# Normalising the chunks of a routed layer in twos, and in another order beside the expert tiles

**Trace summary.** How to read it: one execution, slowest core, us unless ns; L and a number is a source line. 1 busy time by engine, 2 the same in 40 slices (tenths; PEclk the granted TensorE clock), 3 DMA queues, 4 the chain that set the end, 5 groups by cost and what they waited for, 6 DMA issues and landing times.

```text
span 646.1 us, 13095 instructions
## 1 busy us (share of the span) xinstructions
PE 481.7 (75%) x4432; PEld 402.2 (62%) x4432; DVE 350.1 (54%) x1433; ACT 245.5 (38%) x668; POOL 212.8 (33%) x235
## 2 busy tenths in 40 slices
PE   2589899867929854066979589787998899997600
PEld 2386676336829854035966488784798877997500
DVE  4963811237884955664673567655157650238434
ACT  1424431333202100243555356354375464555402
POOL 2000000017777772041007140275072720076071
PEclk9658999985959866567898889998999899998955
DMA  8580000140000005034405246352176662585211
GB/s 238 162 262 2 1 1 1 65 196 2 4 0 4 4 2 162 2 91 130 135 25 176 83 139 197 98 173 72 35 200 193 174 183 81 166 251 158 63 49 49
DMA packets 75779, 65.05 MB, mean 101 GB/s; under 512 B 10162, under 2 KB 60603, under 8 KB 75715
## 3 DMA queue, kind: packets, MB, share of 16 engines
q1 hardware_dynamic: 52290, 47.64, 24.8%
q0 software_dynamic: 6656, 8.44, 4.8%
q10 hardware_dynamic: 16768, 8.13, 4.3%
HBM read 41.63 MB, written 22.55 MB: 99 GB/s over the span
## 4 chain that ended last, share of the span: by engine, by line
PE 49%; DVE 32%; issue 7%; ACT 5%; POOL 2%; DMA 2%; SPq 1%; POOLq 0%; ACTq 0%; DVEq 0%
PE PS L1804 8%; PE PS L1815 7%; PE PS L1787 5%; DVE oht L1131 4%; PE PS L1776 3%; DVE onehot L1151 3%; PE PS L1688 2%; PE PS L1641 2%; PE PS L1511 2%; PE PS L1559 2%; POOL yg L630 2%; DVE sh L1335 2%; DVE st L1199 2%; PE PS L1691 2%; DVE root L1217 1%
## 5 line engine op out<-in xcount | busy, mean ns | idle before, releaser
L853 ACT ACTIVATE gT<-PS,biasT 128x128 f32<-128x128 f32 x368 | 103.8, 369 | 70.2 <-PE PS L1804 69.3
L602 POOL DMA_INDIRECT gathered<-scores,idx x80 | 81.2, 1015 | 116.0 <-DMA scores<-dstage 91.9
L1804 PE MATMUL PS<-xsT,w1t 128*128 128x128 f32 x736 | 105.7, 290 | 18.3 <-issue 15.6
L1804 PEld LDWEIGHTS PS<-xsT,w1t 128*128 128x128 f32 x736 | 95.9, 204 | 23.5 <-issue 23.0
L618 POOL DMA_INDIRECT sorted<-X,pos_i x64 | 64.6, 1009 | 134.8 <-DVE pos_i L1298 115.7
L1815 PE MATMUL PS<-w,gT 128*128 x736 | 100.3, 282 | 0.7 <-ACT gT L853 0.7
L630 POOL DMA_INDIRECT yg<-result,pos_i x64 | 61.1, 955 | 114.4 <-DMA result<-yt 60.6
L1815 PEld LDWEIGHTS PS<-w,gT 128*128 128x128 f32 x736 | 93.0, 198 | 1.2 <-issue 1.1
L1325 DVE COPY yt<-PS 128x256 f32<-128x256 f32 (+1 forms) x48 | 19.8, 412 | 73.0 <-PE PS L1815 70.8
L1318 DVE COPY xsT<-PS 128x256 f32<-128x256 f32 (+1 forms) x48 | 19.3, 407 | 40.4 <-PE PS L1795 40.2
L1787 PEld LDWEIGHTS PS<-w2s,hs 128*128 128x128 f32 x256 | 32.5, 207 | 9.3 <-ACT combT L828 5.1
(11 more groups left out here) (276 smaller groups left out, 768.9 us busy)
## 6 DMA issues: line engine op xcount, KB each, us to landing
w1t<-in_L_ffn_W_dram SPq DMA_DIRECT2D x92, 256.0 KB, 2.9
xs<-sorted SPq DMA_DIRECT2D x44, 128.0 KB, 2.6
result<-yt ACTq DMA_DIRECT2D x44, 128.0 KB, 2.5
scores<-dstage SPq DMA_DIRECT2D x8, 512.0 KB, 2.6
sorted<-zeros SPq DMA_DIRECT2D x2, 1472.0 KB, 12.8
x<-in_L_attn_dense_dram SPq DMA_DIRECT2D x4, 512.0 KB, 6.5
w<-in_L_ffn_W_dram SPq DMA_DIRECT2D x8, 256.0 KB
out_dram<-fin ACTq DMA_DIRECT2D x8, 256.0 KB, 2.3
```

The costliest lines, as they stand in the source:

```text
L602: pool.indirect_dma_start(gathered[:, j:j + 1], None, table, bass.IndirectOffsetOnAxis(ap=idx[:, j:j + 1], axis=0))\
L853: i = act.activation(gT[:, n % 3, f, :], PS[:, up_bank("tile", n), f * P:(f + 1) * P], ACT.Gelu, bias=biasT[:, f, n:n + 1])
L1804: m = pe.matmul(PS[:, up_bank("tile", n), f * P:(f + 1) * P], w1t[:, n % WS, f * P:(f + 1) * P], xsT[:, g % 2, n - PAIRS[g][0], :], start= ...
```

**Timings so far.**

- median of 3 executions: 648.0 us (645.62 to 649.7)
- the profiled execution's own time: 647.81 us
- its span: 646.1 us
- PE busy: 481.7 us (75%)
- DVE busy: 350.1 us (54%)
- ACT busy: 245.5 us (38%)
- POOL busy: 212.8 us (33%)
- chain that ended last, by engine: PE 49%, DVE 32%, issue 7%, ACT 5%, POOL 2%, DMA 2%
- mean granted clock of TensorE: 0.85

**Task.**

```python
def reference(x, ...):                      # x: (4, 1024, 128) f32
    xa = attention(layernorm(x))            # Nystrom attention + graph gate, ends in:
    #   xl = alpha[:, None] * value; wei = sigmoid(-xl); sw = wei * wei
    #   xo = xl * 2 * sw + 2 * enc * (1 - sw)
    x = x + layernorm(xa)
    h = layernorm(x)
    probs = softmax(h @ gate_w.T)           # 8 experts
    top_w, sel = top_k(probs, 2); top_w /= top_w.sum()
    y = sum over the 2 chosen experts e of top_w * (gelu(h @ W1[e] + b1[e]) @ W2[e] + b2[e])
    y = y + gelu(h @ sW1 + sb1) @ sW2 + sb2
    return x + layernorm(y)                 # F = 512, D = 128
```

**Change tried.** Chunks 1 and 2, 3 and 4, and 6 and 7 share one root1 and one root2, each with 8 columns in place of 4. Before the first tile the kernel now also weighs, mixes, takes the moments of and roots chunk 2 along with chunk 1; root2 and norm2 of chunk 1 move into the tile loop. Rank and locate of part 1 stand at tiles 6 and 7 (10 and 11 before), of part 2 at T1 + 13 and T1 + 14 (T1 + 14, T1 + 15), of part 3 at T2 + 8 and T2 + 9 (T2 + 12, T2 + 13). Chunk 4 is weighed, mixed and rooted beside tiles 9 to 13, where it stood in the joint. ScalarE runs `shared_gelu(0)` ahead of `share(0)`, and `misc_copy(0)` ahead of `mix_norm(1)`; in the second joint its two `mix_norm` calls come after the gelus.

```diff
@@ -265,8 +265,8 @@
         mvx, o = at("mvx", [P, NT, 2], F32, o)
         mvf, o = at("mvf", [P, NT, 2], F32, o)
         root, o = at("root", [P, 3, NT], F32, o)
-        newton, o = at("newton", [P, 3, CH], F32, o)
-        guess, o = at("guess", [P, CH], I32, o)
+        newton, o = at("newton", [P, 3, 2 * CH], F32, o)
+        guess, o = at("guess", [P, 2 * CH], I32, o)
         shiftm, o = at("shiftm", [P, NT], F32, o)
         shiftf, o = at("shiftf", [P, NT], F32, o)
         half_alpha, o = at("half_alpha", [P, TB], F32, o)
@@ -364,43 +364,44 @@
         PAIR0 = [PAIR_OF[TILE0[p]] for p in range(NP)] + [len(PAIRS)]
 
 
-        STEPS = ("weigh", "mix", "spread1", "root1", "skip", "root2", "norm2", "turn", "logits")
+        ROOTS = ((0,), (1, 2), (3, 4), (5,), (6, 7))
+        ROOT_OF = {c: k for k, group in enumerate(ROOTS) for c in group}
         beside2 = {name: [[] for _ in range(NTOT)] for name in
-                   STEPS + ("rank", "locate", "misc", "shared", "gathered", "root3", "added", "gate", "normed", "stored")}
-
-        def chunk_at(c, steps, behind=None):
-            for name, n in zip(STEPS, steps):
-                beside2[name][n].append(c)
-            for name, n in behind if behind is not None else (("gate", max(steps[0] - 1, 0)), ("normed", steps[3] + 1)):
+                   ("weigh", "mix", "spread1", "root1", "skip", "root2", "norm2", "turn", "logits", "rank", "locate", "misc",
+                    "shared", "gathered", "root3", "added", "gate", "normed", "last_normed", "stored")}
+
+        def step_at(name, *pairs):
+            for n, c in pairs:
                 beside2[name][n].append(c)
 
         def route_at(p, steps):
             for name, n in zip(("rank", "locate", "misc"), steps):
                 beside2[name][n].append(p)
 
-        def result_at(c, steps):
-            for name, n in zip(("gathered", "root3", "added", "normed", "stored"), steps + (steps[1] + 1, steps[2] + 1)):
-                beside2[name][n].append(c if name != "normed" else -1 - c)
+        def result_at(c, n):
+            for name, k in zip(("gathered", "root3", "added", "last_normed", "stored"), (0, 1, 3, 2, 4)):
+                beside2[name][n + k].append(c)
 
         CHUNK_PART = [p for p in range(NP) for _ in chunks_of(p)]
         T1, T2, T3 = TILE0[1:NP]
         JOINTS = {T1 - 1: (1, 2), T2 - 1: (3, 4, 5)}
-        chunk_at(2, (0, 1, 2, 3, 5, 6, 7, 8, 9))
-        route_at(1, (10, 11, 12))
-        chunk_at(3, (9, 10, 11, 12) + 3 * (T1 - 1,) + (T1, T1 + 1))
-        chunk_at(4, 4 * (T1 - 1,) + tuple(T1 + k for k in (1, 2, 3, 4, 5)), behind=())
-        chunk_at(5, [T1 + k for k in (4, 5, 6, 7, 9, 10, 11, 12, 13)])
-        route_at(2, [T1 + k for k in (14, 15, 16)])
-        result_at(0, (T1 + 17, T1 + 18, T1 + 20))
-        chunk_at(6, 6 * (T2 - 1,) + (T2, T2 + 1, T2 + 2), behind=())
-        chunk_at(7, [T2 + k for k in (2, 3, 4, 5, 7, 8, 9, 10, 11)])
-        route_at(3, [T2 + k for k in (12, 13, 14)])
-        for k, n in enumerate((16, 20)):
-            result_at(1 + k, (T2 + n, T2 + n + 1, T2 + n + 3))
-        beside2["shared"][T2 + 24].append(6)
-        beside2["shared"][T2 + 27].append(7)
-        for k, n in enumerate((10, 14, 18)):
-            result_at(3 + k, (T3 + n, T3 + n + 1, T3 + n + 3))
+        step_at("skip", (0, 2), (T1 - 1, 3), (T1 - 1, 4), (T1 + 8, 5), (T2 + 1, 6), (T2 + 2, 7))
+        step_at("gate", (8, 3), (9, 4), (T1 + 2, 5))
+        step_at("weigh", (9, 3), (9, 4), (T1 + 3, 5), (T2 - 1, 6), (T2 - 1, 7))
+        step_at("mix", (10, 3), (11, 4), (T1 + 4, 5), (T2 - 1, 6), (T2 - 1, 7))
+        step_at("spread1", (12, 3), (12, 4), (T1 + 5, 5), (T2 - 1, 6), (T2 - 1, 7))
+        step_at("root1", (13, 2), (T1 + 6, 3), (T2 - 1, 4))
+        step_at("normed", (T1 + 7, 5))
+        step_at("root2", (1, 1), (T1 - 1, 2), (T1 + 9, 3), (T2 + 3, 4))
+        step_at("norm2", (2, 1), (3, 2), (T1 + 1, 3), (T1 + 2, 4), (T1 + 10, 5), (T2 + 4, 6), (T2 + 5, 7))
+        step_at("turn", (3, 1), (4, 2), (T1 + 2, 3), (T1 + 3, 4), (T1 + 11, 5), (T2 + 5, 6), (T2 + 6, 7))
+        step_at("logits", (4, 1), (5, 2), (T1 + 3, 3), (T1 + 4, 4), (T1 + 12, 5), (T2 + 6, 6), (T2 + 7, 7))
+        route_at(1, (6, 7, 8))
+        route_at(2, (T1 + 13, T1 + 14, T1 + 15))
+        route_at(3, (T2 + 8, T2 + 9, T2 + 10))
+        for c, n in enumerate((T1 + 17, T2 + 16, T2 + 20, T3 + 10, T3 + 14, T3 + 18)):
+            result_at(c, n)
+        step_at("shared", (T2 + 24, 6), (T2 + 27, 7))
 
         def downs_at(n):
 
@@ -791,7 +792,8 @@
 
                 if c == 0:
                     act.wait_ge(s["alpha_ready"], 2)
-                after(act, s["mix_stats"], c - 1)
+                if c >= 2:
+                    act.wait_ge(s["mix_stats"], ROOT_OF[c - 2] + 1)
                 for t in range(CH):
                     a = (c * CH + t) % TB
                     i = act.activation(sw[:, c % 2, t, :], value[:, (c * CH + t) * P:(c * CH + t + 1) * P], ACT.Tanh,
@@ -802,7 +804,7 @@
 
             def mix_norm(c):
 
-                act.wait_ge(s["mix_stats"], c + 1)
+                act.wait_ge(s["mix_stats"], ROOT_OF[c] + 1)
                 for t in range(CH):
                     a = c * CH + t
                     i = act.activation(yy[:, c % 2, t, :], yy[:, c % 2, t, :], ACT.Identity, bias=shiftm[:, a:a + 1],
@@ -881,10 +883,9 @@
                 for c in beside2["turn"][n]:
                     x2T_copy(c)
                 for c in beside2["normed"][n]:
-                    if c >= 0:
-                        mix_norm(c)
-                    else:
-                        last_norm(-1 - c)
+                    mix_norm(c)
+                for c in beside2["last_normed"][n]:
+                    last_norm(c)
                 for c in beside2["shared"][n]:
                     shared_gelu(c)
                     shared_copy(c)
@@ -898,35 +899,37 @@
                 act.dma_start(rows, yt[:, g % YS, 0:k, :]).then_inc(s[f"y_stored{g % YS}"], 16)
 
             gate(0)
+            gate(1)
             mix_norm(0)
+            gate(2)
             x2T_copy(0)
-            gate(1)
+            shared_gelu(0)
             share(0)
-            shared_gelu(0)
+            misc_copy(0)
             mix_norm(1)
-            misc_copy(0)
+            mix_norm(2)
             shared_copy(0)
             for n in range(NTOT):
                 tile_gelu(n)
-                if n == 0:
-                    x2T_copy(1)
                 for g in results_at(n - 1) if n - 1 not in JOINTS else []:
                     store_pair(g)
                 if n == T1 - 1:
                     shared_gelu(1)
+                    mix_norm(3)
                     shared_gelu(2)
                     shared_copy(1)
-                    gate(4)
+                    mix_norm(4)
                     shared_copy(2)
-                    mix_norm(4)
                 elif n == T2 - 1:
                     gate(6)
                     shared_gelu(3)
-                    mix_norm(6)
+                    gate(7)
                     shared_gelu(4)
                     shared_copy(3)
                     shared_gelu(5)
                     shared_copy(4)
+                    mix_norm(6)
+                    mix_norm(7)
                     shared_copy(5)
                 else:
                     beside_tiles(n)
@@ -1202,15 +1205,15 @@
                     i = dve.bn_aggr(mv[:, c * CH + t, :], st6[:, t, :])
                 ds.done(i)
 
-            def rsqrt(k, mv, c, eps):
-
-
-                cut = slice(c * CH, (c + 1) * CH)
-                v, t, u = (newton[:, i, :] for i in range(3))
+            def rsqrt(k, mv, cut, eps):
+
+                n = cut.stop - cut.start
+                v, t, u = (newton[:, i, 0:n] for i in range(3))
+                y = guess[:, 0:n]
                 r = root[:, k, cut]
                 ds.done(dve.tensor_scalar(v, mv[:, cut, 1], eps, None, ALU.add))
-                ds.done(dve.tensor_scalar(guess[:], v.bitcast(I32), 1, None, ALU.logical_shift_right))
-                ds.done(dve.tensor_scalar(r.bitcast(I32), guess[:], -1.0, float(0x5F3759DF), ALU.mult, ALU.add))
+                ds.done(dve.tensor_scalar(y, v.bitcast(I32), 1, None, ALU.logical_shift_right))
+                ds.done(dve.tensor_scalar(r.bitcast(I32), y, -1.0, float(0x5F3759DF), ALU.mult, ALU.add))
                 for _ in range(3):
                     ds.done(dve.tensor_tensor(t, r, r, ALU.mult))
                     ds.done(dve.scalar_tensor_tensor(u, t, -0.5, v, ALU.mult, ALU.mult))
@@ -1218,6 +1221,9 @@
 
             def chunk(c):
                 return slice(c * CH, (c + 1) * CH)
+
+            def chunks(g):
+                return slice(ROOTS[g][0] * CH, (ROOTS[g][-1] + 1) * CH)
 
             def weigh(c):
 
@@ -1238,9 +1244,10 @@
             def spread1(c):
                 moments(lambda t: yy[:, c % 2, t, :], mvm, c)
 
-            def root1(c):
-                rsqrt(0, mvm, c, EPS / 4)
```

(43 more changed lines are left out.)

**After the run.** The edit saved 2.9% of the run time.

| | before | after |
|---|---|---|
| median | 646.81 us (645.24 to 649.7, 4 runs) | 628.27 us (624.47 to 631.2, 4 runs) |
| ratio | | 0.9714, 95% interval 0.9678 to 0.975 |
| span of the profiled execution | 646.1 us | 629.5 us |

A forecast was written before the change was run, and what follows sets the result against it. The prediction held that VectorE's program order holds TensorE up where the change acts. Its terms, -6.5 - 3.5 - 3 + 3.5 = -9.5 us, gave 638.5 us, range 631 to 647.

The forecast's parts named there:

- The first joint: Before part 1's first tile: chunk 4 gated and rooted earlier, so about 6.5 us of TensorE's 8.37 us idle time return.
- The second joint: TensorE's 3.58 us wait for a gelu held behind chunk 6's normalisation goes with the new order: 3.5 us gained.
- The beginning: Before the first tile: tanh queued behind four gelus and chunk 2's steps, partly covered by scattered rows; first tile 3.5 us later.
- the term of 3 us for everything else: Six roots, some 14 us of VectorE, mostly beside idle time; with part 1's earlier positions, only 3 us of TensorE waits vanish.

**Why the prediction was wrong.**

The main cause of the measured 18.5 us: VectorE and ScalarE, each in its program order, had work standing directly ahead of data that TensorE waited for, and the change took it away, partly by moving it and partly by removing it. Two runs size the parts:

- Moving alone. The kernel before, with no root shared and three orders changed (chunk 1 turned a tile later, chunk 4 prepared beside the tiles and not in the first joint, ScalarE's normalisation of chunk 6 behind the shared gelus), went from 646.17 to 631.18 us, 15.0 us.
- Removing. The changed kernel with a root for every chunk again took 641.08 us. That is 12.8 us more than its 628.27, and only 6.5 us less than the 647.63 us of the kernel before that was timed beside it.

The two don't simply add, since the change also puts new work ahead of TensorE's data: a tanh behind four gelus and chunk 2's steps at the beginning, chunk 4's skip in the first joint. Without shared roots it is 9.9 us slower than the three orders alone (641.08 against 631.18). The six roots that it saves, 12.8 us, pay for that and a little more.

Step by step, with what the profiles show. A joint is the stretch between two parts of tiles in which TensorE does the shared expert, the first between tiles 14 and 15, the second between tiles 37 and 38. Times at a tile are those at which its gelu begins, counted from the start of the last stage, less the same for the kernel before.

- The first joint was to give 6.5 us of TensorE's idle time. That idle time fell from 8.37 to 1.86 us, 6.5 us, so this step was right; tile 15 gained only 5.3 us, since the change also made TensorE wait 0.98 us for a shared gelu there, behind the normalisation of chunk 3. Moving chunk 4's first steps alone gave 9.0 us: only chunk 3 is then left in the joint and the granted clock stays at 1.00 behind it, while in the change two skips and a root for both stand there and the first 8 matmuls still take 2.05 us, at the lower level.
- The second joint was to give 3.5 us, the whole wait for a gelu. It gave 3.9 us, but not in that way, and the close number is in part luck. The wait fell by 2.2 us (3.58 to 1.36), because the change put the gate of chunk 7 between the shared gelus; the other 1.7 us are the matmuls behind it, which kept the clock (32 of them took 3.73 us in place of 4.94) and had not been counted. With the whole wait gone, in the kernel before with this order alone, the joint gave 5.3 us.
- The beginning was to cost 3.5 us. The first tile came 3.7 us later; with the tanh put back ahead of the gelus, 0.1 us earlier. The size was right, and the tanh was nearly all of it: chunk 2's steps alone did not make the first tile later, since the scattered rows came no sooner.
- The step that failed is the term of 3 us for everything else: the root work saved and the earlier places of part 1. Beside the two joints and the beginning, the change gained 11.6 us by the profiles (17.08 in all, less 5.29 and 3.91 for the joints, plus the 3.67 of the beginning). With this size the sum is -6.5 - 3.5 - 11.6 + 3.5 = -18.1 us, from 648.0 to 629.9 us, outside the range that was given. 6.6 us of it lie between tiles 0 and 1. There the kernel before had TensorE turn chunk 1 ahead of tile 1, behind VectorE's root2 and norm2 of that chunk: an idle time of 2.56 us, 3 us of transposes and logits on the path, and 10 us at half clock. That row was in the trace and was not priced. Moving those two steps alone brought tile 1 forward by 5.2 us and the kernel to 643.78 us. Another 4.3 us lie between tiles 1 and 14.
- The same step took VectorE's idle time beside the tiles as a reason that the six roots, about 14 us, were mostly hidden. They were not: 12.8 us came back by the medians when they were put back, and 8.0 us by the two profiled executions. Three of them were seen to stand directly ahead of something that TensorE waits for: the first pair's copy (tile 0 another 2.3 us later), the pair's copy at the first joint (a wait of 4.20 us in place of 1.86), the norm2 of chunk 6 (3.17 in place of 0.72). The first two, 4.6 us, lie inside what was forecast for the beginning and the joint, neither of which counted a root for every chunk; so the roots were in part priced there, and not in the 3 us.

The Trainium skill says in "Perfetto Trace Analysis", Identifying the Most-Contended Engine, that the engine with the highest occupancy is the one to optimise first. Taken by itself that would point at TensorE (matmuls 75% of the span, weight loads 62%) and away from VectorE (54%); here the six VectorE roots were worth 8 to 13 us with TensorE's instructions untouched. The same page's Optimization Strategy, to find the gaps on that engine and what releases each, is what this trace bears out: at two of the three places (chunk 1's turn, the second joint) the gap has its releaser beside it, and at the first joint, where the profile says "issue", the copy that begins just ahead of the matmuls tells it.

What stays open: the parts of the change that moved rank and locate of the parts forward were not run alone. Tiles 1 to 9 got 3.9 us longer and tiles 9 to 14 8.2 us shorter, most of which looks like the same work in other places. The net 4.3 us are waits in part: between tiles 1 and 14 TensorE's wait for the table of tile owners, made by the locate step, fell from 2.91 to 1.72 us, and a wait of 1.10 us for chunk 2's norm2 is gone. Which of the moves did it was not separated.

**What to carry to other kernels.**

When an engine works in program order, its average load does not tell whether one of its instructions is hidden: look at what stands right behind it, and who waits for that. Before pricing a reordering, list every gap of the bound engine in the stretch that changes, one by one with its releaser, also the small ones at the start; a lump for "the rest" is where the error sat here. Add to each gap the slow matmuls behind it, and look for new waits that the new order makes.

**What the hardware showed that was not expected.**

A root over 8 columns takes as long as one over 4. Timeline of the changed kernel, first and last of its instructions:

```profile
295.85 0.17 DVE L1214 TENSOR_SCALAR newton<-mvm 128x8 f32<-128x8 f32 x1
...
298.28 0.17 DVE L1250 SCALAR_TENSOR_TENSOR shiftm<-mvm,root 128x8 f32<-128x8 f32 x1
```

From start to start 2.43 us, and 2.38 us with 4 columns (263.62 to 266.00, the first root of the kernel before): twice the width, 0.05 us more for the 12 instructions. The Trainium skill's "VectorE: DVE Perf Modes", section on the TRN2 errata, says that each instruction from SBUF pays a fixed latency that does not grow with its width; the rows agree.

Removing an idle time of 8.37 us gave 9.0 us. In the kernel before, TensorE's granted clock was 0.50 (1.2 GHz) from 373.2 to 377.0 us, behind that idle time, and 8 matmuls took 2.05 us; with chunk 4's steps out of the joint they took 1.13 us, and with the three orders the granted clock there was 1.00. An idle time of only 2.56 us near the start of the tiles went with 10 us at 0.50; in the 2.50 us from 299.5 to 302.0, in which that idle time begins, TensorE was busy 1.13 us. With chunk 1's turn a tile later TensorE had 16 matmuls ahead of the gap in place of 8, idled 1.67 us, and the granted clock stayed at 1.00.
